# A graph attention layer: nodes projected in a pass of their own, edges merged into state rows linked over three tiles

**Profiler page.** One profiled execution on the slowest core, in us unless ns is written; L12 is line 12 of the kernel. 1 busy time (PEld: TensorE's weight loads), 2 busy tenths in 40 slices (PEclk: granted clock), 3 DMA queues, 4 the chain that ended last, 5 costly groups with the idle time before them and its releaser, 6 DMA issues.

```text
span 3726.1 us, 90780 instructions
## 1 busy us (share of the span) xinstructions
PE 3389.5 (91%) x23526; PEld 2985.9 (80%) x23526; DVE 3222.7 (86%) x11799; ACT 2078.2 (56%) x4904; POOL 2718.8 (73%) x3353
## 2 busy tenths in 40 slices
PE   3449998999998999986999999999999999999999
PEld 1127777777777777766999999999999999999998
DVE  7968999999999999986888888888888888888886
ACT  0003333333333333335777777777777777777776
POOL 0017787878787878765777777777777777777776
PEclk9999999999999999997999999999999999999999
DMA  9992222222222222223555545555554545555553
GB/s 377 427 402 74 75 77 75 77 74 77 74 77 75 76 75 77 75 65 121 154 154 157 154 152 152 152 156 154 155 157 154 153 152 152 153 156 153 157 158 108
DMA packets 207185, 525.57 MB, mean 141 GB/s; under 512 B 23718, under 2 KB 125604, under 8 KB 200868
## 3 DMA queue, kind: packets, MB, share of 16 engines
q1 hardware_dynamic: 169508, 419.02, 34.0%
q0 software_dynamic: 37632, 106.02, 9.6%
HBM read 285.71 MB, written 239.24 MB: 141 GB/s over the span
## 4 chain that ended last, share of the span: by engine, by line
PE 54%; DVE 0%; ACT 0%; DMA 0%; POOL 0%; issue 0%; POOLq 0%; DVEq 0%
PE p L994 15%; PE p L973 15%; PE p L1006 15%; PE pt L984 5%; PE pt L963 5%; DVE cT L800 0%; DMA xs<-in_x 0%; DVE sta L843 0%; DVE nT L821 0%; DVE r L839 0%; ACT cen L944 0%; DVE sta L808 0%; POOL uT L891 0%; POOLq L696 0%; ACT nT L929 0%
## 5 line engine op out<-in xcount | busy, mean ns | idle before, releaser
L896 POOL TENSOR_TENSOR xb<-xs,b2b 128x1024 f32<-128x1024 f32 x196 | 474.0, 2418 | 266.7 <-DVE y L829 266.7
L994 PE MATMUL p<-wi,cT 128*128 128x256 f32 x4704 | 607.4, 285 | 4.5 <-DVE cT L800 4.5
L973 PE MATMUL p<-w2p,uT 128*128 128x256 f32 x4704 | 605.2, 285 | 1.1 <-POOL uT L891 1.1
L489 ACT ACTIVATE hg<-xg,nmr,rstd 128x256 f32<-128x256 f32 x392 | 214.0, 593 | 678.2 <-DVE nmr L593 665.8
L1006 PE MATMUL p<-nT,w1p 128*128 128x512 f32 x2352 | 580.9, 395 | 3.1 <-DVE nT L821 3.1
L994 PEld LDWEIGHTS p<-wi,cT 128*128 128x128 f32 x4704 | 573.6, 190 | 5.2 <-DVE cT L800 5.2
L973 PEld LDWEIGHTS p<-w2p,uT 128*128 128x128 f32 x4704 | 569.4, 189 | 1.5 <-POOL uT L891 1.3
L554 PE MATMUL pG<-ident,raw 128*128 128x128 f32 x3136 | 553.7, 306 | 0.0
L891 POOL TENSOR_TENSOR uT<-up,uT 128x512 fp32r<-128x512 f32 x392 | 497.5, 1292 | 15.5 <-ACT uT L921 12.2
L1006 PEld LDWEIGHTS p<-nT,w1p 128*128 128x128 f32 x2352 | 426.2, 187 | 93.3 <-DVE nT L821 3.6
L554 PEld LDWEIGHTS pG<-ident,raw 128*128 128x128 f32 x3136 | 482.8, 194 | 18.8
(11 more groups left out here) (140 smaller groups left out, 7155.2 us busy)
## 6 DMA issues: line engine op xcount, KB each, us to landing
table<-fill SPq DMA_DIRECT2D x49, 2176.0 KB, 52.6
xs<-in_x SPq DMA_DIRECT2D x196, 512.0 KB, 3.4
msg<-table SPq DMA_DIRECT2D x196, 512.0 KB, 6.4
out<-y SPq DMA_DIRECT2D x196, 512.0 KB, 6.8
xg<-in_x,taken POOLq DMA_INDIRECT x392, 2.8
old<-table,taken POOLq DMA_INDIRECT x196
table<-new,taken POOLq DMA_INDIRECT x196, 2.6
wf<-in_L_gnn_W SPq DMA_DIRECT2D x1, 256.0 KB, 4.2
```

The costliest lines, as they stand in the source:

```text
L896: pool.tensor_tensor(xb[:, k], xs[:, k], b2b[:].rearrange("p (a n) -> p a n", a=1).broadcast_to([P, Q, D]), ALU.add).then_inc(xb_made, 1)
L973: ins = nc.tensor.matmul(p3[:, q // 2, (q % 2) * D:(q % 2 + 1) * D], uT[d][:, j, c, q * P:(q + 1) * P], w2p[e][:, c], start=(n == 0 and c ...
L994: ins = nc.tensor.matmul(p1[:, q // 2, (q % 2) * D:(q % 2 + 1) * D], cT[d][:, j, c, q * P:(q + 1) * P], wi[e][:, c], start=(n == 0 and c = ...
```

**Timings so far.**

| what | value |
|---|---|
| median time of 3 runs | 3725.8 us (3722.71 to 3727.59) |
| span of the profiled execution | 3726.1 us |
| busy share PE / DVE / POOL / ACT | 91% / 86% / 73% / 56% |
| chain that ended last: PE L994, L973, L1006 | 15% each of the span |
| the same chain: transposes L984, L963 | 5% each |
| 128x512 eviction to a high part, ACT L910 | 595 ns, 392 times |
| 128x512 low part, DVE L800 and L821 | 686 ns each, 392 times each |
| bn_stats of 128x256, DVE L808 and L843 | 411 and 409 ns, 784 times each |
| low part of uT, POOL L891 | 1292 ns, 392 times |
| xs, msg, out: 512 KB transfers | 196 of each |

**Reference program.**

```python
h = relu(layernorm(x))                                  # N x 256
xp = (h @ W).reshape(N, 8, 32)
a_src = einsum('nhd,hd->nh', xp, att_src); a_dst = einsum('nhd,hd->nh', xp, att_dst)
e = leaky_relu(a_src[src] + a_dst[dst], 0.2)            # edges, and one self edge per node
ex = exp(e - segment_max(e, dst)[dst])
alpha = ex / (segment_sum(ex, dst)[dst] + 1e-16)
r = segment_sum(alpha[:, :, None] * xp[src], dst).reshape(N, 256) + bias + h
hn = layernorm(r) * ln_g + ln_b
out = x + relu(hn @ W1 + b1) @ W2 + b2
```

**Change tried.** A first stage now takes all nodes in chunks of 512: norm, Relu, transposes, and one product with `W` widened by the two attention columns (272 columns). It writes two rows per node: `xp_rows` (both attention terms, projection) and `state_rows` (projection plus bias, a sum of 1, the self edge's score), so nothing is filled beforehand. The same stage compares targets in three neighbouring tiles and writes the masks to DRAM. The edge stage gathers one finished row and one row's attention term per edge, works on scores four tiles at a time, and links state rows over three tiles: a row is read when the tile three before it has been stored. The row stage has no `W` product; it uses the kept norms to rebuild `h` and adds the state row. The core of the diff:

```diff
-    table = nc.dram_tensor("table", [NT, NR], F32, kind="Internal").ap()
+    xp_rows = nc.dram_tensor("xp_rows", [N, DX], F32, kind="Internal").ap()
+    state_rows = nc.dram_tensor("state_rows", [NS, DS], F32, kind="Internal").ap()
+    mask_rows = nc.dram_tensor("mask_rows", [P, C * 3 * P], BF16, kind="Internal").ap()
...
+# first stage, all nodes
+                        sp.dma_start(rows(xp_rows, o, 0, DX), ev[:, k, :, 0:DX]).then_inc(rows_out[k], 16)
+                        sp.dma_start(rows(state_rows, o, 0, DS), ev[:, k, :, A2:RW]).then_inc(rows_out[k], 16)
...
+                        pool.tensor_tensor(ev[:, k, :, A2:DX], ev[:, k, :, A2:DX], biasb[:].rearrange("p (a n) -> p a n", a=1).broadcast_to([P, Q, D]),
+                                           ALU.add).then_inc(biased, 1)
...
+                            nc.scalar.activation(hT[0][:, j, c], pt[:, c], ACT.Copy).then_inc(hT_high, 1)
...
+                            ins = nc.scalar.activation(hs[:, j, q], xs[:, k, q], ACT.Relu, bias=norm[:, j, 1, q:q + 1], scale=norm[:, j, 0, q:q + 1])
...
+                            ins = nc.scalar.activation(ev[:, k, q, 0:DX], p1[:, q, 0:DX], ACT.Copy)
...
+                        if m.after(1):
+                            pe.wait_ge(evicted, m.n)
+                        for q in range(Q):
+                            for n, (d, e) in enumerate(THREE):
+                                for c in range(KC):
+                                    ins = nc.tensor.matmul(p1[:, q, 0:DX], hT[d][:, j, c, q * P:(q + 1) * P], wx[e][:, c],
+                                                           start=(n == 0 and c == 0), stop=(n == 2 and c == KC - 1))
...
+# edge stage
+                    ahead, g, t, o, e = at(-1), at(0), at(10), at(11), at(13)
...
+                        if o.after(3):
+                            pool.wait_ge(stored, 16 * (o.n - 2))
...
+                        pool.indirect_dma_start(old[:, k], None, state_rows, bass.IndirectOffsetOnAxis(taken_r[:, o.slot(16), 0:1], 0)).then_inc(old_landed[k], 16)
...
+                        pool.indirect_dma_start(xg[:, g.slot(16)], None, xp_rows, bass.IndirectOffsetOnAxis(taken_x[:, g.slot(8), 0:1], 0)).then_inc(x_landed[g.slot(8)], 16)
+                        pool.indirect_dma_start(ag[:, g.slot(16)], None, xp_rows, bass.IndirectOffsetOnAxis(taken_x[:, g.slot(8), 1:2], 0),
+                                                element_offset=H).then_inc(x_landed[g.slot(8)], 16)
...
+                                nc.tensor.matmul(pS[:, 0:A2], m32[:, k, 2], new[:, k2, D:DS], start=True, stop=False)
+                            nc.tensor.matmul(pS[:, 0:A2], m32[:, k, 1], new[:, k1, D:DS], start=not c.after(2), stop=True).then_inc(state_linked, 1)
...
+                        ins = nc.tensor.matmul(pF[j][:, 0:D], ident[:], old[:, k, 0:D], start=True, stop=not c.after(1))
+                        if c.after(2):
+                            nc.tensor.matmul(pF[j][:, 0:D], m32[:, k, 2], new[:, k2, 0:D], start=False, stop=False)
+                        if c.after(1):
+                            pe.wait_ge(new_made, c.n)
+                            ins = nc.tensor.matmul(pF[j][:, 0:D], m32[:, k, 1], new[:, k1, 0:D], start=False, stop=True)
...
+                            nc.vector.tensor_reduce(stt[:, s:s + 4, 2, 2 * i:2 * i + 2].rearrange("p t h -> p h t"), pG[:], AX_X, ALU.max).then_inc(largest, 1)
...
 # row stage
-                            nc.vector.scalar_tensor_tensor(r[:, j, q], p1[:, q // 2, (q % 2) * D:(q % 2 + 1) * D],
-                                                           rsn[:, j, 0, q:q + 1], msg[:, j, q], ALU.mult, ALU.add).then_inc(r_made, 1)
+                            ins = nc.vector.tensor_scalar(hs[:, q], xs[:, k, q], norm[:, k, 0, q:q + 1], norm[:, k, 1, q:q + 1], ALU.mult, ALU.add)
...
+                        nc.vector.scalar_tensor_tensor(r[:, j], hs[:], 0.0, msg[:, j], ALU.max, ALU.add).then_inc(r_made, 1)
...
-                                    ins = nc.tensor.matmul(p1[:, q // 2, (q % 2) * D:(q % 2 + 1) * D], cT[d][:, j, c, q * P:(q + 1) * P],
-                                                           wi[e][:, c], start=(n == 0 and c == 0), stop=(n == 2 and c == KC - 1))
```

More of the change, by code:

```diff
@@ L89, in ps, with rows @@
             return stack.enter_context(nc.psum_tensor(name, shape, F32))
-        passed = {nc.vector: sem("passed_vector"), nc.gpsimd: sem("passed_gpsimd"), nc.scalar: sem("passed_scalar")}
+        passed = {nc.vector: sem("passed_vector"), nc.gpsimd: sem("passed_gpsimd"), nc.scalar: sem("passed_scalar"),
+                  nc.tensor: sem("passed_tensor"), nc.sync: sem("passed_sync")}
         def own_wait(eng):
             eng.sem_inc(passed[eng])
+        def rows(of, at, first_col, cols):
+            if at.looped:
+                first = at.n * CH
+            else:
+                first = min(at.n * CH, N - CH)
+            return of[bass.ds(first, CH), first_col:first_col + cols].rearrange("(p q) n -> p q n", q=Q)
         ident = sb("ident", [P, P])
-        below = sb("below", [P, P])
+        identb = sb("identb", [P, P], BF16)
         half = sb("half", [P, 8])
[L101 to L107, removed]
+        power = sb("power", [P, 1])
+        inverse = sb("inverse", [P, 1])
+        ones_col = sb("ones_col", [P, 1], BF16)
+        power_col = sb("power_col", [P, 1], BF16)
+        pick = sb("pick", [A2, H, P], F32R)
+        wx = [sb(f"wx{k}", [P, KC, DX], F32R) for k in range(2)]
         w1p = [sb(f"w1p{k}", [P, KC, D], F32R) for k in range(2)]
@@ L111, in gat_kernel @@
         b2b = sb("b2b", [P, D])
[L114 to L117, removed]
+        biasb = sb("biasb", [P, D])
         spare = sb("spare", [P, 1])
[L119 to L125, removed]
+        norms = sb("norms", [P, NC, 2, Q])
+        x_index = sb("x_index", [P, C, 2], I32)
+        row_index = sb("row_index", [P, C, 2], I32)
+        d_value = sb("d_value", [P, C + 2])
+        leads = sb("leads", [P, C + 2])
+        meets = sb("meets", [P, C + 1])
+        carry = sb("carry", [P, C, 2])
         with ExitStack() as st:
@@ new lines, in gat_kernel @@
+            xs_in = [sem(f"xs_in{k}", st) for k in range(4)]
+            rows_out = [sem(f"rows_out{k}", st) for k in range(4)]
+            normed = sem("normed", st)
+            eps_added = sem("eps_added", st)
+            rooted = sem("rooted", st)
+            shifted1 = sem("shifted1", st)
+            kept_norms = sem("kept_norms", st)
+            h_made = sem("h_made", st)
+            h_turned = sem("h_turned", st)
+            hT_high = sem("hT_high", st)
+            hT_low = sem("hT_low", st)
@@ L273, in gat_kernel, with step @@
             block = st.enter_context(nc.Block())
+            DEPTH = 5
             @block.sync
             def _(sp):
-                fill_table(sp, EARLY, NB)
+                def step(at):
+                    a, g, o = at(0), at(2), at(5)
+                    if a.live:
+                        k = a.slot(4)
+                        if a.after(4):
+                            sp.wait_ge(h_made, a.n - 3)
+                        sp.dma_start(xs[:, k], rows(x, a, 0, D)).then_inc(xs_in[k], 16)
+                    if g.live and g.slot(4) == 0:
+                        sp.wait_ge(compared, g.n + 4)
+                        own_wait(sp)
+                        sp.dma_start(mask_rows[:, bass.ds(g.n * (3 * P), 12 * P)], mk[:].rearrange("p l t n -> p (l t n)")).then_inc(mask_out, 16)
+                    if o.live:
+                        k = o.slot(4)
+                        sp.wait_ge(biased, o.n + 1)
+                        own_wait(sp)
+                        sp.wait_ge(self_scored, 2 * (o.n + 1))
+                        if not o.looped and o.n == NC - 1:
+                            sp.wait_ge(rows_out[(k - 1) % 4], 32 * ((o.n - 1) // 4 + 1))
+                        sp.dma_start(rows(xp_rows, o, 0, DX), ev[:, k, :, 0:DX]).then_inc(rows_out[k], 16)
+                        sp.dma_start(rows(state_rows, o, 0, DS), ev[:, k, :, A2:RW]).then_inc(rows_out[k], 16)
+                pipeline(sp, step, NC, DEPTH, 4)
+                for k in range(4):
+                    sp.wait_ge(rows_out[k], 32 * (NC // 4))
+                sp.wait_ge(mask_out, 4 * C)
@@ new lines, in _, with step @@
+            @block.scalar
+            def _(act):
+                act.wait_ge(one_set, 1)
+                def step(at):
+                    h, a, e = at(1), at(2), at(3)
+                    if a.live:
+                        j = a.slot(2)
+                        for c in range(KC):
+                            act.wait_ge(h_turned, 2 * a.n + c + 1)
+                            if a.after(2) and c == 0:
+                                act.wait_ge(times_w, Q * (a.n - 1))
+                                act.wait_ge(hT_low, 2 * (a.n - 1))
+                            nc.scalar.activation(hT[0][:, j, c], pt[:, c], ACT.Copy).then_inc(hT_high, 1)
+                    if h.live:
```

(143 more changed lines are left out.)

911 lines of the change are left out of this document (395 added, 516 removed).

**Forecast.** The prediction took POOL to bound the rows, POOL transfers and DVE state work the edges, and ACT, DMA and waits the projection: start and drains 60 + projection 1120 + edges 960 + rows 1470 = 3610 us, range 3390 to 3880.

**Outcome.** Change in run time: +24.0%.

| | before | after |
|---|---|---|
| median time, 4 runs each | 3726.7 us (3722.71 to 3727.97) | 4617.1 us (4603.58 to 4636.19) |
| span of the profiled execution | 3726.1 us | 4617.9 us |
| ahead of the edges (fill; projection stage) | 289 | 1426 |
| edge stage (196 tiles) | 1399 | 1432 |
| row stage (196 chunks), from its first load | 2038 | 1760 |

The ratio is 1.2396, 95% interval 1.2365 to 1.2426: slower by 24%. The stages are cut at the last bias addition of the projection and at the first load of x by the row stage (1687.8 us before, 2858.2 after). Before, fill and edges overlap; the edges are taken as 196 times 800/112 = 7.14 us, from the earlier trace rows, and the rest of 1687.8 is the 289. The new stage costs 1137 us more than what it replaced, the edges cost 33 more, and the rows give back 278: 892 in all.

What follows compares the result with a forecast made beforehand.

Steps and rivals of the forecast that it cites:

- The fill goes, about 250 us, and the row stage loses one of its three groups of products: Before the edges and in the row stage: about 250 us of fill gone, PE falls from 10.2 to about 6.6 us a chunk.
- An edge tile at 4.9 us: Edge stage: four POOL transfers at about 1 us each and serial DVE state work make about 4.7, taken 4.9; 960 us against 1400.
- A chunk of the projection at 5.7 us: New projection stage: PE some 4.3 us a chunk, ACT 5.2, DMA 5.3, with the waits 5.7; 1120 us.
- The strongest way to the other side: Projection's three transfers and in-order ACT wait on each other, 6.4 us; row stage 8.0 us; 3842 us in all; slower 0.32.
- A chunk of rows at 7.5 us, set by GpSimd: Row stage: POOL carries it with 7.2 us, DVE and ACT close behind at 6.5 to 7; 1470 us against about 2000.

**Why the prediction was wrong.**

The forecast was 3610 us, 3% faster; the kernel took 4617 us, 24% slower. Main cause: the change adds a pass over all nodes that costs 1426 us where fill and start cost 289, and what was to pay for it did not come. The rows, from which 530 us were expected, gave back 278. The edges, from which 440 us were expected, gave back nothing (1432 us against about 1399): TensorE was granted its 1.2 GHz level in much of that stage (mean clock 0.66, against 0.99 before), and at that level it is the busiest engine there.

- **The fill goes, about 250 us, and the row stage loses one of its three groups of products: right as removals.** TensorE left the row stage's path as said (busy without a gap before, 81% after).
- **An edge tile at 4.9 us: the step that failed most, by about 470 us (960 forecast, 1432 taken).** The forecast added up GpSimd's four transfers and VectorE's state work, and put TensorE at nothing once norms, transposes and projections were gone. The runs showed TensorE in its place: its products take 3.6 to 4.2 us of a tile at the full clock, and 7.4 to 8.1 us at the half. At a clock of 0.9 or more the tiles did take 5.2 us in the mean and 4.7 in the median, so the rest of the sum was near; at the half clock they take 8.2. About 65 us more lie ahead of the first tile and behind the last. Two products per tile added, of which nothing is read, took the stage to 1335 us and its clock to 0.85. With ScalarE's masks made earlier, which closes a pause of TensorE in every fourth tile, the kernel took 4479 us and the stage 1295 at a clock of 0.73; with both, 4409 us and 1219 at 0.89. Adding work that shortens a stage shows that the clock is a cause there and not only a sign of waiting. It is not all of the miss: at 0.89 a tile still takes 5.9 us. The late masks are one pause of several; most falls of the clock in the changed kernel came behind waits for VectorE's reduction or for the old state row, and no run removed those.
- **A chunk of the projection at 5.7 us: mis-sized, by about 300 us (1120 forecast, 1426 taken with the start).** Measured were 7.1 us. Three chunks in four averaged 6.1; the fourth took 10.2, because TensorE's mask transposes wait for the end of VectorE's step and stood ahead of the product with `W`. With the product put first the kernel took 4452 us and the chunk 6.3. The strongest way to the other side had 6.4 us for this stage, but put it down to the transfers and ScalarE waiting on each other. The DMA engines are 72% busy, and moved 273 GB/s instead of 243 once the order was mended.
- **A chunk of rows at 7.5 us, set by GpSimd: mis-sized, by about 290 us (1470 forecast, 1760 taken).** Measured were 9.0. The sum of GpSimd's operations was nearly right (7.2 us forecast, 7.7 busy), its neighbours were not: the new VectorE operations (the scaled rows of x and the sum r) read and write SBUF only and stretch beside GpSimd's, and VectorE's step begins with an operation, the low part of the transposed rows (nT), that waits for ScalarE. Moving the scaled rows to ScalarE gave 4619 us, moving nT back in VectorE's step 4618, both together 4447 us and 8.2 us a chunk, with GpSimd busy for 95% of the time. GpSimd's addition of x and bias (xb) one step later, to spare it a wait, made the kernel slower, 4865 us.

Taken in the stage that each one touched, the repairs are worth 149 us (order of the projection), 213 (masks and unread products) and 143 (rows), 505 together if they add; that would be about 4112 us (an estimate, not run), still above 3727. So orders and the clock explain about half of the 1007 us by which the forecast was off; the rest is that each stage still runs above the forecast (1277, 1219 and 1617 us against 1120, 960 and 1470), and its cause stays open. The range ended at 3880 because the way to the other side raised two stages, to 1254 and 1568 us, and left the edges at 960; all three came out higher, and the edges most. The three misses have one form: each stage was priced by its busiest engine plus a small margin, while in each the engines wait in a ring, every one working through its steps in a fixed order.

The Trainium skill, "TensorE: Matmul & The Clock Gate", Part 1, says that the clock follows how busy the engine has been lately and that pauses bring it back to half. The trace agrees on the fall: in the run with six unread products a tile, six of them took 1.62 us, and 2.91 us behind a pause of 1.67 us. It also shows tiles at the half clock in which the records have TensorE busy for 7.40 of 7.40 us, so a busy share in the records is no pledge of the full clock. The Trainium skill, "SBUF — State Buffer", section "Who interferes with whom", has VectorE and GpSimd share a port pair that one holds for a whole instruction. The trace agrees: beside an xb of 2.37 us four scaled rows took 3.44 us instead of 1.4, and the first of them ended just behind xb. On the other side GpSimd's low part of uT, 1.54 us in the changed kernel, returned to 1.28 us when nT was moved and r no longer ran beside it; with the scaled rows on ScalarE alone it stayed at 1.53.

**What to carry to other kernels.**

When a change takes the bottleneck engine's work away, price the next stage as a ring: follow one item through every in-order queue, and look at what stands ahead of it in each queue at the step that serves several items at once. Price TensorE's chain at both clock levels when the change leaves pauses in it. A reorder that gains nothing may have removed a real limit with another of the same height behind it; only both edits together tell.

**What the runs showed of the hardware.**

- Extra TensorE work shortened a stage: two unread 128x512 products a tile took the edge stage from 1432 to 1335 us (clock from 0.66 to 0.85), and from 1295 to 1219 where the masks were early (0.73 to 0.89).
- The half clock lasted over several edge tiles in a row while TensorE was recorded as busy throughout (7.40 of 7.40 us in one tile, 8.13 of 8.42 in another, both at 0.50; between 2069 and 2117 us the clock was 0.51 with TensorE recorded as busy for 44.6 of 48.0 us).
- VectorE operations with all operands in SBUF stretched beside GpSimd's: in the changed kernel a scaled row (hs_) took 383 to 418 ns beside GpSimd's small operations, and 1042 to 2484 ns beside xb; r took 1224 to 1228 ns, and up to 2204 beside uT. In the kernel before, r had one operand in PSUM and took 469 to 485 ns per 256 columns throughout, beside xb too:

```profile
L839 DVE SCALAR_TENSOR_TENSOR r<-p,rsn,msg x784: 469/474/485, 1703.1 to 3696.8; 128x256 f32<-128x256 f32 x196
```

- A stretched operation ended with its neighbour: with nT moved, the first scaled row took 2.48 us in 194 of 196 chunks and ended 0.15 us behind xb in all of them.
